# Scatters of the third routing group in every second unit, and the experts' first weights loaded at the end of the last attention batch

### What is the reference?

```python
# x: (16, 512, 256)
h = layernorm(x)
q, k, v = h @ Wq.T + bq, h @ Wk.T + bk, h @ Wv.T + bv      # 16 heads of 16
scores = q @ k.T * 16 ** -0.5                              # two corner entries masked
x = x + softmax(scores) @ v @ Wo.T
h = layernorm(x)
gates = sinkhorn((h @ router_w.T + router_b) / temp)       # 3 rounds, per batch
top 2 of 8 gates, normalised
expert(h) = (relu(h @ wg[e]) * (h @ wp[e])) @ wo[e]        # 256 -> 512 -> 256
out = h + sum over the token's 2 experts of gate * expert(h)
```

### Which lines change?

GpSimd issues a scatter in every second unit in bodies 14 and 15, where it issued one in every unit; bodies up to 13 (every fourth unit) and body 16 (every unit) stay as they are. SyncE issues the eight loads of the first four tiles' weights at the end of its body 15, right after the rows of the maxima of head group 2; they stood in body 16, after the rows of head group 3 and ahead of the slots' loads.

```diff
@@ gpsimd, body(b)
                     for n, _, _ in ROUTE_AT["pool"].get(UNITS * b + at, ()):
                         begin_scatter(n)
-                    if at % (4 if b < ROUTED_EARLY else 1) == 0 and UNITS * b + at < MOE_UNIT:
+                    if at % (4 if b < ROUTED_EARLY else 2 if b < B else 1) == 0 and UNITS * b + at < MOE_UNIT:
                         scatter_some(1)
                     early(UNITS * b + at)
@@ sync
-            def first_loads():
-
+            def first_weights():
                 sp.wait_ge(table_set, 1)
                 for r in range(RING):
                     load_up(r, r)
+
+            def first_loads():
+
                 sp.wait_ge(entry_placed, 16 * slots_before(LAST_GROUP))
                 for r in range(METAS):
                     load_meta(r, r)
@@ sync, the end of body(b)
                 if present(b, "next"):
                     place_stack(b + 1, 0, which=(1,))
+                if b == B - 1:
+                    first_weights()
```

### What did one profiled run look like?

The page is one execution under the profiler, slowest core; times in us unless marked ns, Lnnn a source line. Parts: engine busy times, 40 slices in busy tenths (PEclk is TensorE's granted clock), DMA queues, the critical chain, the costliest instruction groups (busy, mean ns, idle before and its releaser), DMA issues.

```text
span 1922.4 us, 29814 instructions
## 1 busy us (share of the span) xinstructions
PE 1852.7 (96%) x9758; PEld 1154.3 (60%) x9759; DVE 1093.4 (57%) x2232; ACT 859.2 (45%) x1576; POOL 814.9 (42%) x963
## 2 busy tenths in 40 slices
PE   6899999999999999999999789999999999999996
PEld 3344444444444444444444258888888888888885
DVE  5688888888998898988889522223111112112111
ACT  2576767666666666666666531111111111111110
POOL 3123323332254533256424535445675544545452
PEclk8799999999999999999999899999999999999998
DMA  3313222222222232232222166556876565655552
GB/s 97 75 56 99 87 80 85 99 82 67 96 85 80 81 97 82 75 89 85 84 75 82 21 195 159 132 133 140 130 154 170 135 155 133 156 139 148 148 140 25
DMA packets 197483, 204.27 MB, mean 106 GB/s; under 512 B 49960, under 2 KB 156448, under 8 KB 197344
## 3 DMA queue, kind: packets, MB, share of 16 engines
q1 hardware_dynamic: 165344, 164.87, 27.6%
q0 software_dynamic: 31360, 37.38, 12.7%
q10 hardware_dynamic: 640, 0.26, 0.1%
HBM read 115.37 MB, written 35.82 MB: 79 GB/s over the span
## 4 chain that ended last, share of the span: by engine, by line
PE 88%; DVE 3%; ACT 2%; issue 2%; DMA 2%; POOL 1%; SPq 1%; ACTq 0%; DVEq 0%; POOLq 0%
PE s L664 25%; PE s L504 22%; PE pv L677 13%; PE misc L504 13%; PE pv L504 11%; DVE mx L1299 2%; PE s L654 2%; PE misc L535 1%; PE misc L564 1%; PE misc L554 1%; ACT qk L837 1%; POOL slots_scratch L1515 1%; DMA out<-prob,meta 1%; ACT prob L905 1%; ACT parts L837 1%
## 5 line engine op out<-in xcount | busy, mean ns | idle before, releaser
L905 ACT ACTIVATE prob<-s 128x512 f32<-128x512 f32 x1024 | 598.2, 598 | 355.6 <-PE s L504 352.6
L1299 DVE TENSOR_REDUCE mx<-s 128x1 f32<-128x512 f32 x1024 | 673.8, 679 | 128.8 <-PE s L504 121.8
L504 PE MATMUL s<-stacks 101*128 101x512 bf16 (+1 forms) x2048 | 609.9, 387 | 22.3 <-DVE mx L1299 8.8
L664 PE MATMUL s<-xin,wup 128*128 128x256 f32 x2272 | 506.5, 380 | 0.0
L664 PEld LDWEIGHTS s<-xin,wup 128*128 128x128 f32 x2272 | 432.3, 191 | 59.6 <-issue 1.8
L504 PEld LDWEIGHTS s<-stacks 101*128 101x128 bf16 (+1 forms) x2048 | 172.9, 98 | 378.3 <-DVE mx L1299 203.2
L1553 POOL DMA_INDIRECT out<-prob,meta x142 | 225.9, 1591 | 338.5 <-DVE prob L1314 211.9
L937 ACT ACTIVATE xc<-s 128x512 f32<-128x512 f32 x142 | 84.8, 597 | 529.0 <-PE s L664 529.0
L1307 DVE TENSOR_TENSOR qk<-xc,s 128x512 f32<-128x512 f32 x142 | 97.6, 688 | 368.2 <-PE s L664 368.2
L504 PE MATMUL pv<-prob,vau 128*32 128x512 f32 x2048 | 274.9, 609 | 2.9 <-DVE o_turned L1273 0.7
L677 PE MATMUL pv<-wos,qk 128*128 x1136 | 258.4, 380 | 0.9 <-DVE qk L1307 0.9
(11 more groups left out here) (176 smaller groups left out, 1303.9 us busy)
## 6 DMA issues: line engine op xcount, KB each, us to landing
stacks<-parts SPq DMA_DIRECT2D x764, 64.0 KB
wup<-in_L_ffn_wg SPq DMA_DIRECT2D x71, 512.0 KB, 4.7
wup<-in_L_ffn_wp SPq DMA_DIRECT2D x71, 512.0 KB, 5.8
xin<-in_L_attn_x SPq DMA_DIRECT2D x16, 512.0 KB, 4.1
xres<-in_L_attn_x SPq DMA_DIRECT2D x16, 512.0 KB
xn_scratch<-xn SPq DMA_DIRECT2D x16, 512.0 KB
out<-xres SPq DMA_DIRECT2D x16, 512.0 KB, 4.1
wos<-in_L_ffn_wo SPq DMA_DIRECT2D x16, 256.0 KB, 2.8
```

The lines of the kernel that those rows point to most:

```text
L504: return nc.tensor.matmul(o, l, r, start=start, stop=stop)
L664: last = nc.tensor.matmul(o[half][:, part * TILE:(part + 1) * TILE], wup[:, r % RING, which, k, (2 * half + part) * P:(2 * half + part + 1 ...
L905: nc.scalar.activation(prob[:, t % 2, u % GH, :], s2[:, u % 2, :], ACT.Exp).then_inc(exp_done, 1)
L1299: nc.vector.tensor_reduce(mx[:, g % 2, s % TT, s // TT:s // TT + 1], s1[:, s1_bank(g * STEP + s), :], AX_X, ALU.max)\
```

### How long did it take before?

| what | value |
|---|---|
| time, median of 3 runs | 1923.35 us (1922.01 to 1923.97) |
| profiled execution: time | 1924.15 us |
| profiled execution: span | 1922.4 us |
| TensorE (PE) matmuls busy | 1852.7 us, 96% |
| VectorE (DVE) busy | 1093.4 us, 57% |
| ScalarE (ACT) busy | 859.2 us, 45% |
| GpSimd (POOL) busy | 814.9 us, 42% |
| PE share of the chain that ended last | 88% |

### What did the forecast say?

VectorE and TensorE pace attention to about 1072 us, then GpSimd limits. About 11 us of stall vanishes, part returns; the first turn comes 8 us earlier, less 1.5 us low clock, gaining 6.5 to 7: 1916.5 us, between 1911.5 and 1921.

### What happened to the run time?

The changed kernel took 1913.54 us (median; 1912.76 to 1916.07), the kernel before 1923.8 us (1922.01 to 1923.99): 10.3 us less; both are medians of five runs, the three of the section on the kernel before among them. The profiled execution after took 1914.09 us, its span is 1912.3 us (before 1924.15 and 1922.4), so the trace shows 10.1 us of it.

What follows compares the result with a forecast made beforehand.

Steps and rivals of the forecast that it cites:

- The stall and its clock: Before the third maxima's split: TensorE's 8.24 us wait and about 3 us of low clock vanish, about 11 us.
- The late scatters: Body 16: twelve scatters, 15 us, move behind the split, end near 1105 us; first gather near 1110, turn near 1116.
- The way to a slower kernel: Late scatters, their landing and maxima's rows behind 4 MB of weights hold the first turn until about 1126 us: 1927 us.
- 6.3 us: From gather to first turn of its rows, taken from the old trace, putting the turn near 1116 us, 8 us earlier.
- The extra 1.5 us of low clock at the first tiles: After TensorE's longer wait at the first turn: perhaps 1.5 us more low clock, subtracted from the 8 us.
- TensorE was to stand 7 us at the first turn: TensorE gets to the first turn near 1109 us and stands some 7 us instead of 3.67.
- The maxima's rows behind the weights: Last maxima's rows queue behind the weights issued near 1076 us; a microsecond or two of stall, absorbed by the later wait.

Runs made afterwards that it cites:

- six late scatters: Against the changed kernel, body 15 scatters in every unit up to 33, then every second, leaving six for body 16: 1909.14 us, ratio 0.9927.

### Why was the prediction right, and where its terms were off?

**The main cause.** The kernel became 10.3 us faster (1923.8 to 1913.54 us) through two edits in one passage; alone they bring 3.0 and 5.8 us. First, GpSimd, with a scatter in every second unit, splits the row maxima of the third head group before TensorE needs them. That took away a TensorE stall of 8.24 us and 3.07 us of low clock behind it, and body 16 begins 11.83 us earlier. Second, the experts' first weights leave the DMA engines before the last scatters have to land, so the gathered rows come in time to keep it. With the spacing alone TensorE stood 8.83 us before its first turn (transpose) of the gathered rows and the kernel took 1920.15 us, where the kernel before took 1923.18 in the same comparison. The weights' move alone kept the large stall (8.67 us), took away the smaller wait of 3.67 us ahead of the experts' tiles, and gave 1917.34 us. So the largest stall in the trace was not the larger part of the gain: the spacing is worth 3.0 us alone and 3.8 on top of the weights' move, the weights' move 5.8 us alone and 6.6 on top of the spacing. The intervals of the two single gains (1.2 to 5.0 and 3.5 to 7.9 us) overlap, but their traces, read between the same two points of the work, give the same order: 3.6 and 5.6 us.

**The stall and its clock.** The prediction said that the 8.24 us wait goes, with about 3 us of low clock. Both held: the third maxima's rows came 8.76 us earlier (0.5 us of it from a shorter wait for the stacks' rows ahead of them), and body 16 began at 1084.5 us, where 1085 was said. The granted clock was 0.74 from 1072 to 1084 us before, and 1.00 after. That the clock falls behind a wait agrees with the Trainium skill, "TensorE: Matmul & The Clock Gate", Part 1, where the clock follows how busy the engine has lately been.

**The late scatters.** The prediction let twelve scatters follow in body 16, the last done near 1105 us, the slots (the lists by expert that the gathers read) asked for near 1107 and the first gather near 1110. The trace shows 1104.5, 1107.39 and 1110.02. That this chain limits the gain is shown by two runs: with six late scatters the kernel took 1909.14 us and TensorE no longer waited for the first rows; with TensorE's wait earlier in body 16 shortened from 2.16 to 0.92 us, it waited 5.42 us for the gathered rows instead of 2.47, and the kernel took 1913.9 us, no less than the change. The way to a slower kernel that the prediction named, the first turn held until about 1126 us, did not come: the first turn was at 1114.33.

**Terms mis-sized, by about 3 us in sum.** The measured time lies inside the range of 1911.5 to 1921 us, 3 us under the 1916.5 us predicted. Two terms of the sum were off, both too pessimistic, by 1.7 and 1.5 us; a third error did not reach the time.

- From the first gather to the first turn of its rows, 6.3 us were carried over from the kernel before; it took 1114.33 - 1110.02 = 4.3 us, and the turn came 1.7 us earlier than the 1116 us said. The old interval had bulk traffic beside it, though not the weights, which had left the DMA engines by about 1116 us (13 GB/s from 1116 to 1118). At 1118.83 and 1119.34 us, right behind the gather at 1118.09, SyncE issued two writes of 512 KB (`xn_scratch`, `out`), and from 1118.1 to 1124.3 us the DMA engines moved 231 GB/s at a share of 0.77. After the change the first gather starts 2.6 us behind the first slots' load and not 7.7, so it is through before SyncE, busy 8.4 us with the slots' loads, comes to these writes at 1115.82; from 1110 to 1114.3 us the share was 0.33, at 64 GB/s. With the spacing alone, where the weights had not moved but the writes came behind the turn too, the interval was 4.33 us as well. No run moved the writes by themselves.
- The extra 1.5 us of low clock at the first tiles did not come: from the first turn to the third it took 14.1 us before (1138.44 - 1124.34) and 14.0 us after (1128.37 - 1114.33).
- TensorE was to stand 7 us at the first turn, and stood 2.47. Of the difference 1.7 us are the earlier turn; the rest is that TensorE got there at 1111.9 us and not at 1109, since it waits 2.16 us (0.74 before) at the pv matmuls near 1090 us and runs at the low clock behind it. The prediction had not seen this: a late scatter stands ahead of the rsqrt on GpSimd, VectorE waits for that (3.00 us, 1.74 before), and TensorE for VectorE. That it did not spoil the time is luck and not foresight: the later wait took it up.

**The maxima's rows behind the weights.** The last maxima's rows were to queue behind the 4 MB of weights, for a microsecond or two of stall absorbed later. No wait of TensorE for them shows in body 16 after.

**What the weights held up.** Before the kernel with the spacing alone ran, it was held that the weights would delay the loads of the slots, for 1917.5 us; it took 1920.15. They held up the landing of the last scatters, on another queue: 9.93 us from the last scatter's issue to the first slots' load, against 3.88 us with the weights moved. In the kernel before, whose last scatter had been issued at 1087.68 us, long before the weights, they did stand beside the slots' loads: 7.7 us from the first of these to the first gather, 2.6 us in both kernels with the new spacing. The Trainium skill, "DMA: Bandwidth & Descriptors", Queues, rings and completion order, says in its paragraph on copies from SyncE and ScalarE that the write which signals completion lands only after all earlier writes of its DMA engine, across queues. That the same holds for GpSimd's scatter would fit the 9.93 us, but this is not shown: no run here separates it from plain contention at a DMA share of 0.99.

### What carries over to other kernels?

Off the critical path is not free on an engine that works in order: count how many background operations stand ahead of each one that the busy engine waits for, and pace them slower than the work they run beside. When the background work has a deadline of its own (here the first slots' load), space it only where there is a near reader, and let it run closely packed where there is slack. Send bulk loads while the DMA engines have little to do, not beside the small transfers on which a chain of loads depends; and before a latency is carried over from an old trace, look which transfers stood beside it and whether they still will. The largest stall in a trace is not yet the largest gain: ask what the engine will wait for next once it is gone.

### What did the runs show of the hardware?

A wait of TensorE of 2.16 us in body 16 was followed by a lower granted clock (0.89 from 1084 to 1100 us): eight pv matmuls took 1.93 us behind it with the change, 1.94 with the spacing alone and 1.47 with six late scatters. A wait of 0.92 us at the same place, with the scatter ahead of the rsqrt left out, was not followed by one (granted clock 1.00, 1.07 us). What TensorE did before is nearly the same in all of them.

The landing of an indirect scatter of 8-byte entries, on which the next load depends, was held up by bulk loads on another engine's queue: 9.93 us from its issue to that load at a DMA share of 0.99, instead of 3.88 us at 0.07.

A gather and the turn of its rows took 6.3 us with 1 MB of writes beside them and 4.3 us without.
